# Strip attentions: score products contract over all 32 rows of a strip, and the RMS scaling runs four slots later

### Which function is being tuned?

```python
# differential: 16 heads, each with two score maps of depth 8
scores = jnp.einsum('bhtd,bhsd->bhts', q, k)          # q, k: 32 x 8 wide (k repeated)
probs  = softmax(scores + causal).reshape(B, H, 2, T, T)
aw     = probs[:, :, 0] - lam * probs[:, :, 1]
attn   = jnp.einsum('bhts,bhsd->bhtd', aw, v)
attn   = attn * rsqrt(mean(attn * attn, -1) + EPS) * g_subln * (1 - LAMBDA_INIT)
y      = attn.reshape(B, T, E) @ Wo + bo
# rope: 16 heads, one score map of depth 16
scores = jnp.einsum('bhid,bhjd->bhij', rope(q), rope(k)) / sqrt(16)
y      = (softmax(causal(scores)) @ v).reshape(B, T, E) @ Wo
```

### Which lines change?

Both score products contract over all 32 rows of the strip instead of the 8 or 24 (plain, differential), 9 or 25 (shifted, differential), 16 (plain, rope) or 17 rows (shifted, rope) that they need. The other rows of k's strip are zero. The row of k that holds -1 is now part of the plain scores too, so the maxima's place in `q_rows` is cleared for each batch before its q is written: one clear per map and batch, twelve in all. The RMS scaling of the differential stage moves four slots back, and its output part three.

```diff
-    RMS_LAG = ROWS_LAG + 5
-    OUT_LAG = ROWS_LAG + (8 if kind == "differential" else 2)
+    RMS_LAG = ROWS_LAG + 9
+    OUT_LAG = ROWS_LAG + (11 if kind == "differential" else 2)
...
-                rows = slice(STRIP * j, STRIP * j + STEP * m + dk)
+                rows = slice(STRIP * j, STRIP * (j + 1))
                 s = b * NG + g
                 for i, at in QUERY_LANES[lane_kind]:
                     last = nc.tensor.matmul(c.bank[:, S_BANKS[lane % len(S_BANKS)], at:at + (i + 1) * P],
...
-                rows = slice(STRIP * j, STRIP * j + STEP * m + dk + 1)
+                rows = slice(STRIP * j, STRIP * (j + 1))
                 s = b * NG + g
-                strip = slice(STRIP * j, STRIP * (j + 1))
                 bank = c.bank[:, E_BANKS[lane % len(E_BANKS)], :]
...
-                        nc.tensor.matmul(bank[:, first:first + STRIP], future[strip, part, :], eye[strip, :],
+                        nc.tensor.matmul(bank[:, first:first + STRIP], future[rows, part, :], eye[rows, :],
...
                 bank = m_bank(n)
+                if (what, part) == ("q", 0):
+                    for m in range(maps):
+                        at = STEP * m + dk
+                        nc.vector.memset(q_rows[:, b % 2, :, :, at:at + 1], 0.0)
```

### What does the profiler show before the change?

One profiled execution on the slowest core, in us unless ns is written; L12 is line 12 of the kernel. 1 busy time (PEld: TensorE's weight loads), 2 busy tenths in 40 slices (PEclk: granted clock), 3 DMA queues, 4 the chain that ended last, 5 costly groups with the idle time before them and its releaser, 6 DMA issues. The chain is left out here.

```text
span 4115.9 us, 58932 instructions
## 1 busy us (share of the span) xinstructions
PE 3637.3 (88%) x21072; PEld 2190.9 (53%) x21108; DVE 2083.7 (51%) x5905; ACT 1318.5 (32%) x3253; POOL 433.6 (11%) x996
## 2 busy tenths in 40 slices
PE   8999999975999999557777777899997999799998
PEld 5656565653656655344545544444444665544444
DVE  4444444553555554468778796333334443433333
ACT  2333233320334343128586684100001334210000
POOL 0000000001010111105152342000001000000000
PEclk9999999986667766579999999999997887899999
DMA  2111111100000000010000001122110000112211
GB/s 66 48 37 46 40 46 36 46 29 12 1 1 1 2 1 1 6 39 2 2 2 2 2 2 50 15 43 42 31 16 13 1 1 1 49 23 39 43 31 31
DMA packets 34787, 92.37 MB, mean 22 GB/s; under 512 B 6244, under 2 KB 11492, under 8 KB 31976
## 3 DMA queue, kind: packets, MB, share of 16 engines
q1 hardware_dynamic: 31464, 80.69, 8.4%
q0 software_dynamic: 3072, 8.39, 0.7%
HBM read 69.93 MB, written 2.10 MB: 17 GB/s over the span
## 5 line engine op out<-in xcount | busy, mean ns | idle before, releaser
L1880 DVE CUSTOM_DVE_ANT_0 differential_added<-bank,differential_mask 128x384 f32<-128x384 f32 (+3 forms) x512 | 230.1, 488 | 245.8 <-PE bank L1702 240.8
L1702 PE MATMUL bank<-differential_k_strip,differential_q_strip 24*128 24x384 f32 (+7 forms) x1024 | 321.7, 620 | 18.7 <-DVE differential_q_rows L1880 17.9
L1725 PE MATMUL bank<-differential_q_strip,differential_k_strip 9*128 9x512 f32 (+7 forms) x1024 | 309.3, 591 | 0.0
L1116 ACT ACTIVATE splat_probs<-bank,splat_neg_max 128x128 f32<-128x128 f32 (+3 forms) x512 | 270.3, 544 | 41.7 <-DVE splat_neg_max L1310 40.0
L2332 ACT ACTIVATE moe_silu<-bank 128x512 f32<-128x512 f32 x64 | 38.2, 597 | 739.0 <-PE bank L2227 739.0
L696 DVE COPY big_pT<-bank 128x128 f32<-128x128 f32 (+3 forms) x256 | 125.7, 491 | 290.1 <-PE bank L546 288.9
L1786 ACT ACTIVATE differential_pT<-bank 128x512 f32<-128x512 f32 (+1 forms) x384 | 185.3, 524 | 229.6 <-PE bank L1725 228.5
L523 PE MATMUL bank<-x_normed_T,big_w 128*128 128x512 f32 x512 | 250.7, 614 | 0.0
L1310 DVE TENSOR_REDUCE splat_neg_max<-bank 128x1 f32<-128x128 f32 (+3 forms) x512 | 225.8, 483 | 35.3 <-PE bank L1005 35.0
L639 ACT ACTIVATE big_probs<-bank,big_neg_max 128x128 f32<-128x128 f32 (+3 forms) x256 | 134.3, 527 | 336.2 <-DVE big_neg_max L683 336.2
L2220 PE MATMUL bank<-moe_xeT,moe_w 128*128 128x512 f32 x512 | 236.8, 605 | 0.0
(11 more groups left out here) (362 smaller groups left out, 7550.4 us busy)
## 6 DMA issues: line engine op xcount, KB each, us to landing
big_w<-in_big_w SPq DMA_DIRECT2D x64, 449.0 KB, 3.2
moe_w<-in_moe_w SPq DMA_DIRECT2D x16, 1248.0 KB, 5.7
moe_rep<-moe_softT SPq DMA_DIRECT2D x128, 128.0 KB
big_wo<-in_big_wo POOLq DMA_DIRECT2D x64, 128.0 KB, 2.3
moe_sw<-in_moe_shared SPq DMA_DIRECT2D x2, 1088.0 KB, 5.2
x_resid<-in_x SPq DMA_DIRECT2D x1, 2048.0 KB, 8.4
out<-x_resid SPq DMA_DIRECT2D x1, 2048.0 KB, 7.5
splat_pT<-in_splat_pos SPq DMA_DIRECT2D x1, 1024.0 KB, 6.9
```

Of the source, the lines that this page charges most:

```text
L1116: nc.scalar.activation(probs[m][:, n % (LAG + 1), 0:width], c.bank[:, 2 * m + n % DEEP, 0:width], ACT.Exp, bias=neg_max[m][:, n:n + 1], ac ...
L1702: last = nc.tensor.matmul(c.bank[:, S_BANKS[lane % len(S_BANKS)], at:at + (i + 1) * P], q_strip[rows, s % 2, i * P:(i + 1) * P], k_strip[m ...
L1725: last = nc.tensor.matmul(bank[:, at:at + T - i * P], k_strip[m][rows, s % 3, i * P:(i + 1) * P], q2_strip[rows, s % 2, i * P:T], start=Fa ...
L1880: last = nc.vector.tensor_tensor_reduce(added[:, lane % len(S_BANKS), at:at + width], bank[:, at:at + width], mask[:, T - width:T], 1.0, - ...
```

### What were the times without the change?

| what | value |
|---|---|
| time, median of 3 (lowest to highest) | 4116.94 us (4112.19 to 4117.27) |
| profiled execution: time / span | 4117.61 us / 4115.9 us |
| mean granted TensorE clock | 0.878 |
| TensorE matmul busy | 3637.3 us (88%) x21072 |
| VectorE busy | 2083.7 us (51%) x5905 |
| ScalarE busy | 1318.5 us (32%) x3253 |
| GpSimd busy | 433.6 us (11%) x996 |
| plain scores, differential (L1702), matmul busy | 321.7 us x1024, 620 ns each |
| shifted scores, differential (L1725), matmul busy | 309.3 us x1024, 591 ns each |
| plain scores, rope (L1702), matmul busy | 171.4 us x512, 563 ns each |

### Faster or slower?

New time over old: 0.9669, so faster.

| | before | changed |
|---|---|---|
| time, median of 4 runs each (lowest to highest) | 4114.77 us (4112.19 to 4117.27) | 3977.03 us (3972.6 to 3987.25) |
| ratio to before, 95% interval | 1 | 0.9669 (0.9646 to 0.9691) |
| span of the profiled execution | 4115.9 us | 3970.9 us |
| mean granted TensorE clock | 0.878 | 0.917 |
| differential loop, first plain to last shifted score | 1030.8 to 1661.9: 631.1 us | 1029.2 to 1581.9: 552.7 us |

The change is 138 us faster. The two loops account for it: 78.4 us and 64.3 us, 142.7 of the 145.0 us between the profiled spans.

The account below looks back on a forecast made before the run. TensorE, at a lowered clock, was taken to bound the kernel. About 60% of up to 180 us (differential loop) and up to 77 us (rope loop) would return, about 150 us, giving 3970 us, range 3865 to 4095 us.

Parts of the forecast that it names:

- TensorE bounds both loops, and its clock is not lost to idleness: Strip attentions: TensorE busy 47.5 to 50 of 50 us, clock mostly 0.67 to 0.83, at 0.50 even when fully busy.
- The slow stretch pairs 24-row with 9-row products, the fast ones 24-row with 25-row: Differential stage: array use sets fast stretches (clock 1.00) apart from slow ones (0.50), TensorE equally busy in both.
- Rows that carry zeros count for the clock: Both score products: zero-filled rows should count as work for the clock, since most of the 24 rows are zeros already.
- The clock then holds near 1.00 for most of both stages: Differential and rope loops: clock rises from about 0.70 and 0.78, worth up to 180 us and 77 us.
- At one clock the products cost the same: Score products of both stages: the change adds no matmul and no column, so no cost at an equal clock.
- 60% of the lost clock comes back: Both loops: about 150 us gained, because VectorE, busy 26 to 29 of 50 us in differential, starts to hold TensorE.
- The later scaling takes away a wait of 3.6 us and keeps it from growing: RMS scaling, differential stage: the longer lag removes one 3.6 us wait and prevents growth when slots get shorter.
- The twelve clears fall into VectorE's free time: Clears of the maxima's place in `q_rows`: the twelve small clears fall into VectorE's free half.
- The other side, 4130 us from the lags if zero rows don't count: Only the lag is left, three slots of about 1.4 us in four batches: about 4130 us; slower had chance 0.09.

### Why was the prediction right, and where its sum was not?

The main cause of the measured outcome is TensorE's clock. With all 32 rows of a strip in the contraction its mean granted clock rose from 0.70 to 0.84 in the differential loop and from 0.78 to 0.97 in the rope loop, and TensorE, busy for 96% of those loops and more, went through the same products in 78.4 and 64.3 us less. The rows do it, and nothing else in the change: with the 32 rows and their clears alone and both lags as before the kernel took 3968.7 us (ratio to before 0.9635); with the lags alone it took 4120.2 us (ratio 1.0006).

- *TensorE bounds both loops, and its clock is not lost to idleness.* Right. When the gaps behind VectorE were taken away and the few rows kept, TensorE was busy for 604.71 of 607.50 us, and the clock stood at 0.72. The Trainium skill's page "TensorE: Matmul & The Clock Gate", section "Part 1: The HAM clock gate", has the clock follow how busy TensorE has been. The trace goes further: with 8 to 25 rows in use it was busy without a break from 1270 to 1280 us, and the clock fell from 1.00 to 0.50 in the middle of it, so being busy isn't enough.
- *The slow stretch pairs 24-row with 9-row products, the fast ones 24-row with 25-row.* That few rows go with the lower clock was right, the reading of the rows in part wrong. In the slow window that it named, 1312 to 1314 us, TensorE ran transposes and then 24-row with 25-row products, like the fast window at 1320. The clock had fallen before, at 1303.1 us, behind 8-row with 9-row products (from 1299.1 to 1302.3 us). With the gaps taken away and the few rows kept, each of the 25 falls between 1090 and 1600 us came with 8-row products among the last that had run, beside 9-row or 25-row ones.
- *Rows that carry zeros count for the clock.* Right. In rope the rows from 17 on (counted from 0) are zero in both operands; in differential the added rows are zero in k, and q's hold in part the other map's values. With 24 and 25 rows instead of 16 and 17 the rope loop's mean clock went from 0.78 to 0.94, with 32 to 0.97, and the whole kernel took 3998.1 and 3977.03 us. No run filled the added rows with other values, so whether those would count for more isn't known.
- *The clock then holds near 1.00 for most of both stages.* Right for rope, at 1.00 for 266 of 297 us. In differential the mean of 0.84 means that about a third of the loop still ran at the lower level.
- *At one clock the products cost the same.* Right: the plain scores of the differential stage last 267 ns at least and 1218 or 1217 ns at most, with 8 and 24 rows as with 32. The Trainium skill's page "TensorE: Matmul & The Clock Gate", section "LDWEIGHTS (loading the stationary operand)", says that a weight load takes its time from its columns and not from its rows. The trace agrees: the shortest load of these strips took 181 ns before and 180 ns after.
- *60% of the lost clock comes back (the gain at a clock of 1.00, less what VectorE would take): 108 of up to 180 us in the differential loop, 46 of up to 77 us in rope.* The total was near (150 us forecast, 138 measured), but by two errors against each other. Rope gave 64.3 us, 83%. Differential gave 78.4 us, 44%. The step that failed is the reason given for the 60%, that VectorE, being busier, would now start to hold TensorE. In rope it didn't: TensorE waited 2.0 us for VectorE's maxima before and after. In differential it had held it already, and TensorE's waits for the maxima only rose from 17.9 to 21.3 us. What cost about half of the missing 102 us is what a gap does to the clock: about 1.4 us in nearly every group, while VectorE finishes a pair of maps in one go, and about 7 or 10 us at the lower clock behind it. With that work spread over five slots and nothing left out, the waits fell to 3.0 us, the loop's clock rose from 0.84 to 0.93, the loop took 498.5 us, 54.2 us less, and the kernel 3920.03 us. Part of the rest is the loop's start: for its first 28 us, while only one of the two score products runs, the clock is 0.52 with whole strips too. Why 32 rows don't raise it there was not tested.
- *The gaps were there before the change too.* The prediction didn't count them, and before the change it hardly mattered: the same spreading was worth 18 us with few rows, about what the waits themselves came to, and 57 us with whole strips. In these runs the rows held the clock up only as long as TensorE wasn't stopped.
- *The later scaling takes away a wait of 3.6 us and keeps it from growing.* Half right, and worth no time. The wait is still there: VectorE waited 7.2 us in two waits for GpSimd's power before the change and 7.2 us in two after it. It does keep more from coming: with whole strips and the old lag there were eight further waits in the differential loop, 3.7 us in all. But the kernel was not slower for them. The lags are worth nothing that these runs can show.
- *The twelve clears fall into VectorE's free time.* Right: 112 ns each, 1.3 us in all.
- *The other side, 4130 us from the lags if zero rows don't count.* Not what happened, and with the lags alone the kernel, at 4120.2 us (ratio 1.0006), was not measurably slower than before either, so the price of three slots in each batch was not there.

### What carries over to other kernels?

Where TensorE is busy all the time and its granted clock is low all the same, look at how many rows its products use: small contractions can be padded with zeros towards the strip that they sit in, which added no time to a product here and raised the clock. Then look for short gaps that return in each group of work: here their own length (1.4 us) was the small part of the price and the slow stretch behind them the large one, and spreading the work of the engine that caused them cost nothing. A gap worth little in a kernel whose clock is low anyway became worth more once the clock was up, so measure again after each step.

### What did the runs show of the hardware that was not expected?

- The clock fell to 0.50 under a TensorE busy for 2.00 of 2.00 us when the products used 8 to 25 rows of a strip, with no gap ahead of the fall. With the same products over 32 rows, zeros included, it stayed at 1.00 where both score products ran and TensorE had no gap: for 266 us of the rope loop, and with the gaps taken away for 112, 111 and 170 us of the differential loop.
- One gap of 1.4 us was followed, in each of 14 groups, by about 7 or 10 us at 0.50; with VectorE's work on the end of a pair of maps spread over five slots, two gaps of 0.83 us were left and were followed by about 7 us each.
- Whole strips were not enough by themselves: at the start of the differential loop, with plain scores and transposes alone and TensorE busy for 27.84 of 28.00 us, the clock was 0.52.
